# A product-key layer whose row statistics are taken in the attention ahead of it, with reordered work in four other stages

## The diff under test

- Product keys: mean and reciprocal deviation of each row are computed tile by tile in the complex attention (l1a), behind each tile's result, by VectorE and GpSimd; the 16 + 16 operations and the GpSimd step at the start of the product-key layer are gone. The fold's matmuls stand behind all turned rows instead of between the last four. The first products and gelus of tile t+1 are made in the turn of tile t (eight steps ahead rather than one), in a buffer for a whole tile, where they are weighed in place.
- Gated attention: VectorE's part of the gate (add one, reciprocal) is split from its application, which stands behind the copy of the interpolation (`keep_interpolated`); the next tile's statistics stand ahead of `keep_gate`.
- Cross attention: the tail rows are stored and read back by requests of GpSimd (the software DMA queue) instead of SyncE; the next sublayer's weights are requested at the end of SyncE's program.
- Self-attention: the memsets of `fill` come one turn later on VectorE, and the first `queries_and_keys` ahead of that turn's transposes.

```diff
 # self_attention, TensorE
+                if is_turn(i, -QA):
+                    queries_and_keys(1, 0)
                 if there(i, -1) or there(i, XA):
                     turn_rows(i)
-                if there(i, QA):
+                if there(i, QA) and not is_turn(i, -QA):
                     queries_and_keys(i + QA + 1, (par + QA) % 2)
 # self_attention, VectorE
-                if is_turn(i, -XA - 1):
+                if is_turn(i, -XA):
                     fill()
 # cross_attention, SyncE
+            core.load_pack(sp, core.number)
             if mask:
                 load_mask(0)
             for b in range(BT):
                 load_context(0, b)
-            core.load_packs(sp)
-            sp.wait_ge(s["tail_values"], 1)
-            sp.dma_start(core.tail_values, v_tail[:]).then_inc(s["tail_stored"], 16)
-            sp.wait_ge(s["tail_stored"], 16)
-            of_batch = core.tail_values.rearrange("(t b) (c n) -> c t b n", b=BT, c=C)
-            for name, at in (("first_tails", slice(0, 1)), ("rest_of_tails", slice(1, NT))):
-                for c in range(C):
-                    count = at.stop - at.start
-                    sp.dma_start(tails[64 * c:64 * c + 64, at], of_batch[c, at].unsqueeze(0).broadcast_to(
-                        [64, count, BT, P])).then_inc(s[name], 16)
             with sp.Fori(1, NT) as i:
...
                     load_context(i, b)
+            core.load_packs(sp)
 # cross_attention, GpSimd
+            def load_tails(name, first, count):
+                of_batch = core.tail_values.rearrange("(t b) (c n) -> c t b n", b=BT, c=C)
+                at = slice(first, first + count)
+                for c in range(C):
+                    nc.gpsimd.dma_start(tails[64 * c:64 * c + 64, at], of_batch[c, at].unsqueeze(0).broadcast_to(
+                        [64, count, BT, P])).then_inc(s[name], 16)
...
             put_tail_keys(0, 1)
+            pool.wait_ge(s["tail_values"], 1)
+            nc.gpsimd.dma_start(core.tail_values, v_tail[:]).then_inc(s["tail_stored"], 16)
             mask_bias(1)
+            pool.wait_ge(s["tail_stored"], 16)
+            load_tails("first_tails", 0, 1)
+            load_tails("rest_of_tails", 1, NT - 1)
             pool.wait_ge(s["first_tails"], 32)
             shares(0, (0, 1), None)
 # complex_attention, GpSimd
+                if there(i, -1):
+                    next_root(i - 1, i)
+
+            def next_root(i, n):
+
+                wait(pool, s["next_mean_ready"], n)
+                nc.gpsimd.tensor_copy(core.next_mean[:, i, :], next_moments[:, 0:1])
+                nc.gpsimd.tensor_scalar(next_moments[:, 1:2], next_moments[:, 1:2], EPS, None, ALU.add).then_inc(
+                    s["next_var_ready"], 1)
+                wait(pool, s["next_var_ready"], n)
+                nc.gpsimd.tensor_tensor(core.next_rstd[:, i, :], next_moments[:, 1:2], core.table("minus_half"),
+                                        ALU.pow).then_inc(s["next_rstd_ready"], 1)
 # complex_attention, VectorE
+            def next_norm(i, n):
+
+                wait(dve, s["x_done"], n)
+                nc.vector.bn_stats(next_stats[:], core.x[:, i, :]).then_inc(s["next_stats_ready"], 1)
+                after(dve, s["next_rstd_ready"], n - 1, alone=True)
+                wait(dve, s["next_stats_ready"], n)
+                nc.vector.bn_aggr(next_moments[:], next_stats[:]).then_inc(s["next_mean_ready"], 1)
+
             def turn(i, par):
                 if there(i, 0):
                     maxima(i + 1)
+                if there(i, -1):
+                    next_norm(i - 1, i)
                 if there(i, 3):
                     norm_stats(dve, nc, s, i + 4, core.x[:, i + 3, :], stats[:], mean[:])
 # gated_cross_attention, VectorE
                     latent_inverse(n)
                     if not isinstance(i, int) or i > 1:
+                        open_gate(n - 2)
+                    keep_interpolated(n)
+                    if not isinstance(i, int) or i > 1:
                         apply_gate(i - 2, n - 2)
-                    keep_interpolated(n)
                 if now and not_first(i):
                     keep_latent_attention(n - 1)
                     differences(i - 1, n - 1)
-                    keep_gate(n - 1)
-                if now:
-                    keep_context_attention(n)
...
                 if ahead2:
                     norm_stats(dve, nc, s, n + 2, core.x[:, i + 2, :], stats[:], mean[:])
+                if now and not_first(i):
+                    keep_gate(n - 1)
+                if now:
+                    keep_context_attention(n)
 # normed_and_folded, TensorE
             for i in range(NT):
-                if i == NT - FOLDS:
-                    pe.wait_ge(s["keys_loaded"], 32)
-                if i >= NT - FOLDS:
...
                 last.then_inc(s["xn_turned"], 1)
+            pe.wait_ge(s["keys_loaded"], 32)
+            for c in range(C):
+                for a in range(2 * PH):
+                    last = nc.tensor.matmul(ps_f[:, c, a * NK:a * NK + NK], w_q[:, a, c * P:c * P + P],
+                                            keys[:, a, :], start=True, stop=True)
+                last.then_inc(s["folded_ready"], 1)
 # normed_and_folded, VectorE
-            for i in range(NT):
-                nc.vector.bn_stats(stats[:, i, :], core.x[:, i, :]).then_inc(s["stats_ready"], 1)
-            for i in range(NT):
-                dve.wait_ge(s["stats_ready"], i + 1)
-                nc.vector.bn_aggr(mean[:, i, :], stats[:, i, :]).then_inc(s["mean_ready"], 1)
-            wait(dve, s["rstd_ready"], 1)
 # chosen_units, TensorE
                 for k in range(K):
-                    if units and k + 1 < K:
-                        hidden(t, k + 1)
-                    if build and k + 1 == K:
-                        if not units:
-                            pe.wait_ge(units_loaded, 32)
-                        hidden(t + 1, 0)
                     if build:
+                        if not finish and k == 0:
+                            pe.wait_ge(units_loaded, 32)
+                        hidden(t + 1, k)
                         build_plane(t + 1, k)
...
-                    if units:
+                    if finish:
                         outputs(t, k)
 # chosen_units, ScalarE
-                act.wait_ge(s["weighed"], tile * K + (k + 1))
-                nc.scalar.activation(act_out[:, k % 2], ps_u[:, k % 2], ACT.Gelu).then_inc(s["activated"], 1)
...
+                after(act, s["step_done"], tile * K + (k + 3 - K))
+                nc.scalar.activation(units[:, k], ps_u[:, k % 2], ACT.Gelu).then_inc(s["activated"], 1)
...
-                    if units and k + 1 < K:
-                        gelus(t, k + 1)
-                    if build and k + 1 == K:
-                        gelus(t + 1, 0)
+                    if build and not finish:
+                        gelus(t + 1, k)
                     if build:
                         keep_plane(t + 1, 1 - par, k)
...
+                    if build and finish:
+                        gelus(t + 1, k)
```

More of the change, by code:

```diff
@@ L1210, in complex_attention @@
             vectors_kept output_bias xn_turned xnT_ready t_ready tT_ready z_ready z_kept scores_ready max_ready bias_ready
-            exp_ready probs_turned inv_ready y_ready x_biased x_done""")
+            exp_ready probs_turned inv_ready y_ready x_biased x_done
+            next_stats_ready next_mean_ready next_var_ready next_rstd_ready""")
         pack = core.pack(tag)
@@ L1215, in complex_attention @@
         stats, mean, rstd = sb("stats", [P, 6]), sb("mean", [P, 2]), sb("rstd", [P, 1])
+        next_stats, next_moments = sb("next_stats", [P, 6]), sb("next_moments", [P, 2])
         m, n_vo = sb("m", [P, C, D]), sb("n_vo", [P, C, D])
@@ L1271, in turn @@
                         s["x_biased"], 1)
+                if there(i, -1):
[8 more added lines that the diff above has]
+                                        ALU.pow).then_inc(s["next_rstd_ready"], 1)
             all_turns(pool, turn)
+            next_root(NT - 1, NT)
         @block.tensor
@@ L1479, in _ @@
             all_turns(dve, turn)
+            next_norm(NT - 1, NT)
 SEL = 2 * S
@@ L1943, in keep_gate, with open_gate, apply_gate @@
                 nc.vector.tensor_tensor(z[:], ps_y[:, 0:D], gate_bias[:], ALU.add).then_inc(s["z_kept"], 1)
-            def apply_gate(i, n):
+            def open_gate(n):
                 dve.wait_ge(s["e_ready"], n)
                 then(nc.vector.tensor_scalar(e[:], e[:], 1.0, None, ALU.add), "one_plus", n)
-                then(nc.vector.reciprocal(e[:], e[:]), "gate_ready", n)
+                nc.vector.reciprocal(e[:], e[:]).then_inc(s["gate_ready"], 1)
+            def apply_gate(i, n):
+                dve.wait_ge(s["gate_ready"], n)
                 dve.wait_ge(s["diff_ready"], n)
@@ L1987, in _ @@
             staged_tiles(dve, turn, first=2)
+            open_gate(NT - 1)
             apply_gate(NT - 2, NT - 1)
```

(33 more changed lines are left out.)

## The computation

```python
x = x + _L0_xattn_ref(_layernorm(x), ctx, ...)              # gated, on half of the context and back
x = x + _L0_attn_ref(_layernorm(x), ...)
x = x + _L0_ffn_ref(_layernorm(x), ...)
x = x + _L1_xattn_ref(_layernorm(x), ctx, mask, ...)        # L2 and L3 alike
x = x + _L1_attn_ref(_layernorm(x), ...)                    # complex attention
x = x + _L1_ffn_ref(_layernorm(x), ...)                     # product keys
...
def _L1_ffn_ref(inputs, gamma, beta, w_q, keys, key_in, key_out):
    x = inputs.reshape(b * n, d)
    mu = jnp.mean(x, axis=0)                                # over all tokens
    var = jnp.mean(jnp.square(x - mu), axis=0)
    xn = (x - mu) * jax.lax.rsqrt(var + BN_EPS) * gamma + beta
    q = (xn @ w_q.T).reshape(b, n, 2, h, kd).transpose(2, 0, 1, 3, 4)
    sim = jnp.einsum('pbnhd,hkpd->pbnhk', q, keys)          # 8 heads, 64 keys on either side
    s, i = jax.lax.top_k(sim, k)                            # k = 8
    ...                                                     # the 8 best of the 64 sums, with their unit idx
    o = jnp.einsum('bnd,bnhkd->bnhk', inputs, key_in[idx])
    o = jax.nn.gelu(o, approximate=False) * jax.nn.softmax(scores, axis=-1)
    return jnp.einsum('bnhk,bnhkd->bnd', o, key_out[idx])
```

## Where the time went without the edit

| what | value |
|---|---|
| time, median of 3 runs | 3624.07 us (3623.31 to 3625.75) |
| time of the profiled execution | 3624.0 us, its span 3622.2 us |
| granted clock of TensorE, mean | 0.957 |
| busy: TensorE matmuls, weight loads | 3287.8 us (91%), 2628.5 us (73%) |
| busy: VectorE, ScalarE, GpSimd | 2151.3 us (59%), 1425.3 us (39%), 985.2 us (27%) |
| hardware DMA queue, software DMA queue | 215.94 MB, 18.69 MB |

### Its profile

How to read it: one execution, slowest core, us unless ns; L and a number is a source line. 1 busy time by engine, 2 the same in 40 slices (tenths; PEclk the granted TensorE clock), 3 DMA queues, 4 the chain that set the end, 5 groups by cost and what they waited for, 6 DMA issues and landing times. The chain is left out here.

```text
span 3622.2 us, 105658 instructions
## 1 busy us (share of the span) xinstructions
PE 3287.8 (91%) x39322; PEld 2628.5 (73%) x39322; DVE 2151.3 (59%) x7124; ACT 1425.3 (39%) x4207; POOL 985.2 (27%) x1526
## 2 busy tenths in 40 slices
PE   7878798999994999999989999888999899998799
PEld 5657676777773888888967777775666688877576
DVE  4666323555556888889535565673334456667545
ACT  2325333555541333333235555551111455555322
POOL 0102112333322444444323333333110111112321
PEclk9989898999996999999989999988999999999799
DMA  6544324222103000000041111015111411100323
GB/s 216 183 153 170 109 93 125 64 55 55 52 1 138 2 3 3 3 3 2 2 101 47 42 42 39 2 56 173 47 46 67 100 38 38 40 24 1 105 78 114
DMA packets 170905, 238.25 MB, mean 66 GB/s; under 512 B 14456, under 2 KB 146488, under 8 KB 168824
## 3 DMA queue, kind: packets, MB, share of 16 engines
q1 hardware_dynamic: 163824, 215.94, 19.9%
q0 software_dynamic: 6816, 18.69, 1.4%
HBM read 213.61 MB, written 38.94 MB: 70 GB/s over the span
## 5 line engine op out<-in xcount | busy, mean ns | idle before, releaser
L3276 POOL TENSOR_TENSOR l1fu_second_weighed<-l1fu_second,l1fu_parts 128x256 bf16<-128x256 bf16 x384 | 275.7, 746 | 350.6 <-DVE l1fu_second L3520 343.6
L3328 PEld LDWEIGHTS l1fu_ps_u<-l1f_xnT_all,l1f_key_in 128*128 128x128 f32 x2048 | 249.4, 193 | 16.9 <-issue 10.6
L3328 PE MATMUL l1fu_ps_u<-l1f_xnT_all,l1f_key_in 128*128 (+1 forms) x2048 | 250.9, 276 | 8.6 <-issue 8.6
L3339 PE MATMUL l1fu_ps_y<-l1f_key_out,l1fu_weighed 128*128 128x256 f32 x1024 | 251.5, 389 | 0.5 <-DVE l1fu_weighed L3529 0.5
L3401 ACT ACTIVATE l1fu_act_out<-l1fu_ps_u 128x512 f32<-128x512 f32 x128 | 76.5, 598 | 369.8 <-PE l1fu_ps_u L3328 366.7
L3339 PEld LDWEIGHTS l1fu_ps_y<-l1f_key_out,l1fu_weighed 128*128 128x128 f32 x1024 | 185.2, 190 | 31.5 <-issue 6.2
L3515 DVE TENSOR_TENSOR l1fu_first<-l1fu_index,l1fu_counted 128x1024 bf16<-128x1024 bf16 x128 | 168.1, 1313 | 2.6 <-DVE l1fu_parts L3506 1.2
L3318 PE MATMUL l1fu_ps_p<-l1fu_second_weighed,l1fu_first 64*128 64x32 bf16 x6144 | 116.9, 192 | 23.1 <-POOL l1fu_second_weighed L3276 22.0
L3529 DVE TENSOR_TENSOR l1fu_weighed<-l1fu_act_out,l1fu_plane 128x512 f32<-128x512 f32 x128 | 93.5, 731 | 62.8 <-ACT l1fu_act_out L3401 33.5
L3318 PEld LDWEIGHTS l1fu_ps_p<-l1fu_second_weighed,l1fu_first 64*128 64x128 bf16 x6144 | 101.4, 96 | 40.4 <-issue 26.8
L1014 ACT ACTIVATE l3x_scores<-l3x_scores,l3x_minus_big 128x257 f32<-128x257 f32 x256 | 129.0, 511 | 2.8 <-DVE l3x_minus_big L1103 2.8
(11 more groups left out here) (736 smaller groups left out, 8284.0 us busy)
## 6 DMA issues: line engine op xcount, KB each, us to landing
rows_by_expert<-in_zeros_dram SPq DMA_DIRECT2D x1, 17544.0 KB
l0x_ctxT<-in_ctx_T_dram SPq DMA_DIRECT2D x32, 514.0 KB, 5.1
l0x_ctx_rows<-in_ctx_dram SPq DMA_DIRECT2D x64, 256.0 KB, 3.4
l0f_w<-in_L_ffn_w_dram SPq DMA_DIRECT2D x16, 1024.0 KB, 5.3
l1x_ctx_sb<-in_ctx_T_dram SPq DMA_DIRECT2D x64, 256.0 KB, 2.8
l2x_ctx_sb<-in_ctx_T_dram SPq DMA_DIRECT2D x64, 256.0 KB, 2.8
l3x_ctx_sb<-in_ctx_T_dram SPq DMA_DIRECT2D x64, 256.0 KB, 2.8
l1x_mask_raw<-in_mask_int_dram SPq DMA_DIRECT2D x16, 514.0 KB, 4.0
```

The lines of the kernel that those rows point to most:

```text
L3276: last = nc.gpsimd.tensor_tensor(second_weighed[:, k % 2, part], second[:, k % 2], parts[:, 1 - par, part, TC * k:TC * k + TC].unsqueeze(2 ...
L3328: last = nc.tensor.matmul(ps_u[:, k % 2, j, :], key_in[:, c, JS * k + j, :], xnT_all[:, c, bass.ts(tile, P)], start=(c == 0), stop=(c == C ...
L3339: last = nc.tensor.matmul(ps_y, weighed[:, k % 2, j, :], key_out[:, JS * k + j, :], start=(k + j == 0), stop=(k == K - 1 and j == JS - 1))
```

## Expected

The prediction took TensorE (busy 91% of the span) as the bound and summed its waits: 9 + 3 + 9 - 6 + 15 + 9 + 6 = 45 us gained. Allowing for waits that move, it said 3582 us, between 3560 and 3606.

## On the chip

Change in run time: -1.6%.

The changed kernel took 3567.39 us (median of 4 runs, 3560.89 to 3575.17) against 3623.69 us before (3620.67 to 3625.75): a ratio of 0.9844, with a 95% interval of 0.9828 to 0.9861. That is 56 us less. The profiled execution had a span of 3570.0 us against 3622.2 us, and the mean granted clock was 0.958 against 0.957.

The account below looks back on a forecast made before the run.

Parts of the forecast that it names:

- Gated attention, 9 us: Gated attention: two VectorE operations of 0.42 us leave the path to the interpolation, awaited 15.3 us in 14 tiles; 9 us gained.
- Cross attention, 15 us: Three cross attentions: with tail rows on GpSimd, TensorE waits less for the second tile's context; 5 us each, 15 gained.
- The strongest way to a slower kernel: Cross attentions: GpSimd's tail requests delay its first-tile shares 25 us each; 90 us worse, near 3670 us; slower: 0.06.
- The fold of the query weights moved behind all turned rows, 3 us gained: Product-key start: the fold behind the transposes is hidden under the chain of batch statistics; 3 us gained.
- Row statistics taken ahead of the product keys, 9 us: Product-key start: the first transposes' wait for normalized rows falls from 11.9 to about 2.5 us; 9 us gained.
- First products taken out of the last product-key tile, 12 us, less 3 for filling the pipeline: Last product-key tile: seven 1.78 us groups move into waits for one-hot work; 12 us gained, 3 given back for the fill.
- Two more VectorE operations in each turn of the complex attention, 6 us lost: Complex attention: about 0.6 us more VectorE work per tile, little slack in the 3.4 us turn; 0.4 us in 15 turns, 6 lost.
- Self-attention with a later fill, 6 us: Three self-attentions: a later fill shortens waits like the first's 12.0 us; perhaps 2 us in each, 6 gained.

## Review

### Why the prediction was right, and where its terms were not

The main cause of the 56 us is that two kinds of waits of TensorE outside the product keys were removed: the gated attention's waits for VectorE's interpolation and normalized rows, and the cross attentions' waits for the second tile's context. The gated attention's new order alone took 27.5 us off the kernel before (3596.26 us), and the cross attentions' new requests alone 26 us (3597.76 us). The product-key layer that gave the change its name counted for 13.3 us run alone, of which its stages' trace shows 6.8 us. These three gains don't simply add to the 56 us: the runs of one kernel spread over up to 17 us, and the clock in the first 100 us differed from run to run.

The prediction said 3582 us between 3560 and 3606, from a sum of gains of 45 us. Direction and range held, and so did the kind of most mechanisms; the sum was 11 us short, two terms were well too small and one had the wrong sign. That the sum came so near is partly luck. By the stages of the two traces the gated and the cross attentions gained 24 us more than their terms, the complex attention and the product keys together 12 us less than theirs (2.6 us instead of 15), and the other feed-forward layers lost 7 us that no term had.

- **Gated attention, 9 us: mis-sized, it was 20 to 27.** I priced one wait, 15.3 us for the interpolation in 14 tiles, and let 9 us of it go. With only the split of the gate put in, 1.5 us of that wait was left, the turn fell from 13.39 to 12.34 us and the kernel by 18.7 us. The second half of the new order, the statistics ahead of the gate, I didn't price at all: it removes the wait for the normalized rows (9.9 us in 14 tiles before, still 10.2 us with the split alone) and brings the turn to 11.53 us.
- **Cross attention, 15 us: mis-sized, it was 26 to 28.** I counted 5 us for each stage's wait for the second tile's context. These waits were 7.1, 5.5 and 9.7 us, 22.3 us together, and all of them went. And behind each of them TensorE ran at the lower clock for a while, which I left out: in the 30 us around the wait the granted clock was 0.89, 0.89 and 0.83, and 1.00 in all three stages with the wait gone. I also took the tails to be the whole obstacle. With the tails left where they were and only the next sublayer's weights requested last, the kernel already took 12.3 us less: the 64 KB store of the tails had landed in 8.4, 6.9 and 6.9 us behind the weights and then landed in 3.0, 3.8 and 3.0 us. The Trainium skill's page "DMA: Bandwidth & Descriptors", under "Queues, rings and completion order", says that descriptors on one ring are consumed in their order; these landing times agree with it.
- **The strongest way to a slower kernel, GpSimd slow at its requests, didn't happen.** In the whole change it issued the four reads of the tails in 4.45 us, and SyncE had needed 8.19 us for the same four; the shares of the first tile were late by no more than before.
- **The fold of the query weights moved behind all turned rows, 3 us gained: the step that failed.** The stage got 6.7 us longer (19.2 to 25.9 us). I took the fold's 7.6 us from before and hid it under the batch statistics, but after the change it took 13.9 us, all at 1.2 GHz, and the statistics were done 3.3 us into it. An estimate from the two traces: with the fold at its old 7.6 us the stage would have lasted 19.6 us (9.2 us up to the fold, 7.6 us, and 2.8 us from its end to the next stage), so the clock accounts for nearly all of the 6.7 us, but even at the full clock the 3 us would not have come. Put back between the rows, with a wait of 4.07 us for the query weights ahead of it, the fold was no faster (3.5 us for each fourth against 1.90 us before) and the stage lasted 30.6 us. Why the clock stays low there is not settled: before the change the fold came after rows turned with gaps of at most 0.39 us, after it behind two gaps of 0.74 and 1.07 us between the earlier, sparser rows and one of 0.72 us for the query weights. No run changed those gaps alone.
- **Row statistics taken ahead of the product keys, 9 us: nearly right.** TensorE's wait ahead of the first turned rows went from 11.9 to 4.5 us, 7.4 us less; I had expected 2.5 us to be left.
- **First products taken out of the last product-key tile, 12 us, less 3 for filling the pipeline: right, without the 3.** The stage of the units got 12.8 us shorter. The filling took 65.6 us before and after, since the products fell into waits for GpSimd's one-hot work there, as I had said: 19.6 us of them before, 7.4 us after.
- **Two more VectorE operations in each turn of the complex attention, 6 us lost: right in kind, it was 7.7.** The turn went from 3.42 to 4.09 us. I had granted it 0.2 us of slack in a turn; the turn grew by 0.67 us, all of the two operations' 0.61 us and a little more.
- **Self-attention with a later fill, 6 us: the stages got 8.4 us shorter.** No run isolated it, and a part of the 8.4 us is scatter: with the self-attentions left as they were, the three stages took 377.9 to 382.6 us in six traces, against 374.2 us in the changed kernel.

A cost that the prediction didn't have is in the sorted-expert layer l2f, 5.3 us longer in the whole change (371.1 to 376.4 us). It comes with the next weights requested last in the cross attentions, not with the tails on GpSimd's queue: the four kernels that request them last took 375.6 to 377.0 us there, also the one that leaves the tails on SyncE's queue, and the four that don't took 370.9 to 371.5 us. TensorE comes to the layer's first group of expert products 23.6 to 27.2 us into it in the former and after 22.3 us in the latter. Which transfer is late there stays open.

### What to carry to other kernels

When a pipeline's turn holds several waits, price each one that the reordering touches, not only the longest; here each half of the new order shortened the turn by about the wait that it removed. A transfer that was late once cost the wait and then a stretch at the slower clock behind it, so requests that are needed soon belong ahead of weights needed a stage later; but see what the later weights then collide with, as in the expert layer here. Work moved into another stretch of TensorE doesn't keep its old time: cost it at the clock that the stretch is granted, and see how much other work is left to hide it.

### What the runs showed of the hardware

The fold's 64 matmuls of 64 columns, each with a weight load of its own, ran for 13.9 us without a gap and the granted clock stayed at 0.50; the same matmuls, with eight transposes among them and reached at 1.00, stayed at 1.00 for 7.6 us. The complex attention's start, up to its first second product, took 19.0, 20.7, 23.9 and 25.2 us in traces with a mean granted clock of 1.00, 0.92, 0.79 and 0.74 there.

Four requests that spread tail rows over 64 partitions held SyncE for 8.19 us, and its next request for 9.06 us, where GpSimd issued the same four in 4.45 us. The two of 1,920 KB each landed in 21 to 23 us on GpSimd's queue and in 17.5 to 19.9 us on SyncE's. The Trainium skill's page "DMA: Bandwidth & Descriptors", under "Issuing engine by pattern", has requests of SyncE as the generally faster ones. The landing times agree with that; the time for which the issuing engine was held was the shorter one on GpSimd.
